# Other visit sizes, an earlier end of the routed part and a spread-out combine in a fused attention and mixture-of-experts layer

### What is the reference?

```python
xn = layernorm(x)                                   # x: 4 x 2048 x 2048, float32
q, k = rope(xn @ Wq.T), rope(xn @ Wk.T); v = xn @ Wv.T
qf, kf = elu(q) + 1, elu(k) + 1                     # causal linear attention, 16 heads on 4 kv heads
att = (running_sum(kf (x) v) . qf) / (running_sum(kf) . qf + 1e-6)
shared = (silu(xn @ sw_gate) * (xn @ sw_up)) @ sw_down          # inner width 5632
top_w, top_i = top_k(softmax(xn @ router_w.T), 2)               # 8 experts, 2 for each token
routed = sum over the 2 experts of top_w * ((silu(xn @ w_gate[e]) * (xn @ w_up[e])) @ w_down[e])  # 1408
out = x + att @ Wo.T + routed + sigmoid(xn @ shared_gate_w) * shared
```

### What was edited?

VSIZE gets 7 visits of 240 to 360 slots and 7 of up to 128 (2728 slots in all, 2800 before; 25 blocks of 128, 26 before), in another order. The routed part ends twelve shared steps from the end, not nine, and the gathers and combines are spread one by one over those twelve. The attention scores step "as" is put ahead of the stream's step, not behind it. The down projections wait for each of their three weight pieces where it is first used, not for all at their start. The result staging has 3 buffers, not 4.

```diff
--- before.py
+++ after.py
@@ -24,7 +24,7 @@
 
 
 
-VSIZE = [336, 336, 312, 296, 256, 256, 256, 256, 112, 104, 104, 80, 48, 48]
+VSIZE = [360, 352, 320, 264, 256, 256, 240, 128, 128, 128, 120, 72, 56, 48]
 VM = max(VSIZE)
 NV = len(VSIZE)
 VSUB = [(n + 127) // 128 for n in VSIZE]
@@ -75,8 +75,10 @@
 NIDX = NGU + NDA + 4
 ABSENT = 64
 
-ORDER = [0, 1, 2, 3, 8, 4, 9, 5, 10, 6, 11, 7, 12, 13]
+ORDER = [0, 1, 2, 3, 7, 4, 8, 5, 9, 6, 10, 11, 12, 13]
 EARLY = 3
+
+TAIL = 12
 
 
 def make_schedule():
@@ -109,6 +111,9 @@
     ropes = [("ro", batch, i) for batch in range(1, 6) for i in range(8)]
     turn = 0
     for i in range(len(stream) + 5):
+        attention = attention_step(turn) if i >= 27 else []
+        if ("as", turn, 0) in attention:
+            main.append(attention.pop(0))
         if i < len(stream):
             main.append(stream[i])
         if 3 <= i < len(ropes) + 3:
@@ -123,8 +128,8 @@
                 main.append(("sb", k - 1, 0))
             if k <= 14:
                 main.append(("sa", k, 0))
+        main += attention
         if i >= 27:
-            main += attention_step(turn)
             turn += 1
     while turn < 34:
         main += attention_step(turn)
@@ -161,13 +166,13 @@
     visits = []
     for k in range(EARLY, NV):
         visits += routed(k)
-    order += merge(shared[:-9], visits)
-    for k, step in enumerate(shared[-9:]):
+    order += merge(shared[:-TAIL], visits)
+    for k, step in enumerate(shared[-TAIL:]):
         order.append(step)
-        if 4 <= k < 8:
-            order += [("gy", 2 * k - 8, 0), ("gy", 2 * k - 7, 0)]
-        if 2 <= k < 6:
-            order += [("cb", 2 * k - 4, 0), ("cb", 2 * k - 3, 0)]
+        if 4 <= k < 11:
+            order += [("gy", k - 3, 0)] if k > 4 else [("gy", 0, 0), ("gy", 1, 0)]
+        if 2 <= k < 10:
+            order.append(("cb", k - 2, 0))
     return order
 
 
@@ -371,7 +376,7 @@
     OA = nc.alloc_sbuf_tensor("OA", [128, TCH * DM], F32)
     OAB = OA.bitcast(BF16)
     OAI = OA.bitcast(I32)
-    VB = nc.alloc_sbuf_tensor("VB", [128, ICH * VM + IFCH * HP + 48 + NXR * DM + 4 * 1024], BF16)
+    VB = nc.alloc_sbuf_tensor("VB", [128, ICH * VM + IFCH * HP + 24 + NXR * DM + 3 * 1024], BF16)
     VBF = VB.bitcast(F32)
     GSR = nc.alloc_sbuf_tensor("GSR", [128, 2 * VM], F32)
     MASK = nc.alloc_sbuf_tensor("MASK", [128, 128], F32)
@@ -439,7 +444,7 @@
 
 
     XR0, HR0 = 0, ICH * VM
-    XROW0 = HR0 + IFCH * HP + 48
+    XROW0 = HR0 + IFCH * HP + 24
     YST0 = XROW0 + NXR * DM
 
     def xpre(k):
@@ -452,7 +457,7 @@
         return VB[:, XROW0 + (k % NXR) * DM:XROW0 + (k % NXR + 1) * DM]
 
     def yst(k):
-        return VBF[:, YST0 // 2 + (k % 4) * 512:YST0 // 2 + (k % 4 + 1) * 512]
+        return VBF[:, YST0 // 2 + (k % 3) * 512:YST0 // 2 + (k % 3 + 1) * 512]
 
     def yrow(k):
         return VBF[:, (k % 4) * DM:(k % 4 + 1) * DM]
@@ -531,7 +536,7 @@
         s_grp, s_gated = sem("groups_mm"), sem("small_gates")
         s_free = [sem("bank%d_emptied" % i) for i in range(8)]
         s_xrow = [sem("x_row%d_loaded" % i) for i in range(NXR)]
-        s_yst = [sem("y_store%d_done" % i) for i in range(4)]
+        s_yst = [sem("y_store%d_done" % i) for i in range(3)]
         s_yg, s_cb = [sem("y_gather%d_done" % i) for i in range(4)], sem("combined")
         s_out = sem("stored")
 
@@ -746,11 +751,10 @@
             def routed_down(n, j, b):
                 sub = b % 4
                 p = PIECE0[POS[("rd", j, b - sub)]]
-                if sub == 0:
-                    for k in range(3):
-                        loaded(t, p + k)
                 bank_free(t, n, 0)
                 for i in range(IFCH):
+                    if sub == 0 and i % 4 == 0:
+                        loaded(t, p + i // 4)
                     if b == 0 and i == 0:
                         h_emptied(j, PARTS[j][-3])
                     if b == 0 and i in PARTS[j][-2:]:
@@ -774,12 +778,12 @@
                         ins.then_inc(s_grp, 1)
 
             def shared_down(n, u, ft, p):
-                for k in range(3):
-                    loaded(t, p + k)
                 for ctg in range(4):
                     for k in range(2):
                         bank_free(t, n, 2 * ctg + k)
                     for i in range(IFCH):
+                        if ctg == 0 and i % 4 == 0:
+                            loaded(t, p + i // 4)
                         if ft == 0 and ctg == 0 and (i == 0 or i == IFCH - 1):
                             emptied(t, POS[("sg", u, max(i, IFCH - 2))], 3)
                         for k in range(2):
@@ -1248,8 +1252,8 @@
             def routed_y(n, j, b):
                 y, bank = YORD[("rd", j, b)], FILL[n][0][0]
                 s.wait_ge(s_grp, GROUP0[n] + 1)
-                if y >= 4:
-                    s.wait_ge(s_yst[y % 4], 16 * (y // 4))
+                if y >= 3:
+                    s.wait_ge(s_yst[y % 3], 16 * (y // 3))
                 s.copy(yst(y), PS[bank][:, :]).then_inc(s_free[bank], 1)
 
             def shared_silu(n, u, i):
@@ -1369,8 +1373,8 @@
             def gather_y(ct):
                 if ct == 0:
                     g.wait_ge(s_grp, GROUP0[ROUTED_END + 1])
-                    for k in range(4):
-                        g.wait_ge(s_yst[k], 16 * ((len(YORD) - k + 3) // 4))
+                    for k in range(3):
+                        g.wait_ge(s_yst[k], 16 * ((len(YORD) - k + 2) // 3))
                 for k in range(2):
                     r = 2 * ct + k
                     if r >= 4:
@@ -1428,7 +1432,7 @@
                 row = YROW[j] + 128 * sub
                 emptied(sy, n, 0)
                 sy.dma_start(d_y[row:row + rows, ft * 512:(ft + 1) * 512],
-                             yst(y)[0:rows, :]).then_inc(s_yst[y % 4], 16)
+                             yst(y)[0:rows, :]).then_inc(s_yst[y % 3], 16)
 
             def x_back():
                 emptied(sy, POS[("af", 31, 0)], 0)
```

### Where does the old version spend its time?

How to read it: one execution, slowest core, us unless ns; L and a number is a source line. 1 busy time by engine, 2 the same in 40 slices (tenths; PEclk the granted TensorE clock), 3 DMA queues, 4 the chain that set the end, 5 groups by cost and what they waited for, 6 DMA issues and landing times.

```text
span 2336.9 us, 34300 instructions; the slowest of 8 cores (2248.6 to 2336.9 us)
## 1 busy us (share of the span) xinstructions
PE 2126.2 (91%) x13396; PEld 1159.7 (50%) x13396; DVE 562.5 (24%) x1127; ACT 300.5 (13%) x529; POOL 659.9 (28%) x729
## 2 busy tenths in 40 slices
PE   6989998888899999997999899878998999988988
PEld 5534554455454455444654456344654456444433
DVE  7643344346111110001210011111100122100253
ACT  3222232213100000100001010000011000100100
POOL 1033222222221222234222432134223422345230
PEclk9999999999999999999999899989999999988999
DMA  9806777788898799615995399726995499522994
GB/s 271 198 7 108 118 135 150 131 134 148 219 149 159 136 172 158 124 32 95 162 169 114 65 158 172 134 40 112 172 164 106 86 177 167 105 41 46 205 279 138
DMA packets 124291, 318.77 MB, mean 136 GB/s; under 512 B 42216, under 2 KB 43000, under 8 KB 119016
## 3 DMA queue, kind: packets, MB, share of 16 engines
q0 software_dynamic: 102400, 259.60, 65.2%
q1 hardware_dynamic: 21736, 56.98, 7.2%
HBM read 723.14 MB, written 35.86 MB: 325 GB/s over the span
## 4 chain that ended last, share of the span: by engine, by line
PE 77%; DMA 9%; issue 4%; DVE 4%; another core or an unknown queue 2%; DVEq 1%; POOL 1%; ACT 0%; SPq 0%; POOLq 0%; ACTq 0%
PE ps L771 26%; PE ps L735 15%; PE ps L787 12%; PE ps L758 9%; PE ps L605 6%; PE ps L708 4%; DMA RING<-wo_fq 3%; DMA RING<-sw_down_b 2%; DMA VB<-y_slots,YSLOT 2%; DMA VB<-x_prefix 1%; PE pt L720 1%; DMA RC<-route_const 1%; PE ps L619 1%; DVE BN L834 1%
## 5 line engine op out<-in xcount | busy, mean ns | idle before, releaser
L771 PE MATMUL ps<-XN,RING 128*128 128x512 bf16 x2816 | 630.1, 385 | 17.9 <-issue 9.4
L1313 POOL DMA_INDIRECT RING<-w_gate_up,IDX x308 | 309.4, 1004 | 704.7 <-PE ps L771 182.7
L735 PE MATMUL ps<-VB,RING 128*128 128x256 bf16 (+7 forms) x4928 | 453.0, 252 | 45.9 <-issue 41.5
L771 PEld LDWEIGHTS ps<-XN,RING 128*128 128x128 bf16 x2816 | 278.0, 99 | 358.5 <-issue 41.7
L735 PEld LDWEIGHTS ps<-VB,RING 128*128 128x128 bf16 x4928 | 365.6, 99 | 135.6 <-issue 54.3
L787 PE MATMUL ps<-RING,A 128*128 128x512 bf16 x1408 | 320.8, 391 | 41.7 <-DMA RING<-sw_down_b 24.8
L758 PE MATMUL ps<-RING,VB 128*128 128x512 bf16 x1144 | 265.2, 385 | 1.2 <-DVE VB L1108 0.7
L787 PEld LDWEIGHTS ps<-RING,A 128*128 128x128 bf16 x1408 | 140.4, 100 | 218.5 <-issue 63.6
L1121 DVE TENSOR_TENSOR A<-A,ps 128x512 bf16<-128x512 f32 x88 | 60.5, 687 | 602.6 <-PE ps L771 524.5
L1313 POOL DMA_INDIRECT RING<-w_down_a,IDX x112 | 112.1, 1001 | 259.2 <-PE ps L771 55.7
L758 PEld LDWEIGHTS ps<-RING,VB 128*128 128x128 bf16 x1144 | 111.0, 99 | 128.7 <-issue 9.4
(11 more groups left out here) (162 smaller groups left out, 1123.4 us busy)
## 6 DMA issues: line engine op xcount, KB each, us to landing
RING<-sw_gate_up POOLq DMA_DIRECT2D x88, 512.0 KB
OA<-x_main SPq DMA_DIRECT2D x16, 1024.0 KB, 15.0
y_slots<-VB SPq DMA_DIRECT2D x64, 256.0 KB
RING<-sw_down_a POOLq DMA_DIRECT2D x32, 512.0 KB
VB<-x_prefix SPq DMA_DIRECT2D x8, 1024.0 KB, 15.0
RING<-wq_oc POOLq DMA_DIRECT2D x16, 512.0 KB
RING<-wo_fq POOLq DMA_DIRECT2D x16, 512.0 KB
out<-OA SPq DMA_DIRECT2D x32, 256.0 KB, 2.2
```

Source lines behind the costliest of these rows:

```text
L735: ins = t.matmul(PS[bank][:, col:col + nt], piece(p + k)[:, ic * 128:(ic + 1) * 128], VB[:, XR0 + ic * VM:XR0 + ic * VM + nt], start=(ic = ...
L771: ins = t.matmul(PS[FILL[n][2 * tt + half][0]][:, :], piece(p + half)[:, ic * 128:(ic + 1) * 128], XN[:, ic * NT + tt * 512:ic * NT + tt * ...
L1313: g.indirect_dma_start(piece(n, width), None, src.ap(), bass.IndirectOffsetOnAxis(ap=IDX[:, col:col + 1], axis=0), bounds_check=last, oob_ ...
```

### How long did it take before?

| what | before |
|---|---|
| median of 3 runs | 2338.63 us |
| the profiled execution's own time | 2338.58 us |
| its span (core 7, the slowest), mean granted TensorE clock | 2336.9 us, 0.966 |
| spans of cores 0 to 7 | 2274.4, 2248.6, 2262.8, 2284.6, 2289.3, 2279.0, 2311.9, 2336.9 us |
| TensorE matmul busy, core 7 | 2126.2 us (91%) |
| VectorE, ScalarE, GpSimd busy | 562.5, 300.5, 659.9 us |
| moved by DMA, core 7 and each of cores 0 to 5 | 318.77 MB |
| moved by DMA, core 6 | 336.05 MB |
| core 7, 1600 to 1720 us | 171 GB/s in its second half, DMA share 1.04, TensorE busy 60.00 of 60 us |
| core 7, 2020 to 2080 us | 34 GB/s, DMA share 0.18, TensorE busy 50.00 of 60 us |

### What was expected?

TensorE was taken to bound the kernel, busy 2126.2 of 2336.9 us, with DMA close behind. From 2338 us, 56 were saved and 23 given back by filled small visits: 2305 us, range 2262 to 2365.

### What happened to the run time?

Change in run time: +3.3%.

The changed kernel takes 2399.01 us (median of 10 runs, 2381.56 to 2588.03) where the kernel before takes 2323.85 (median of 10 runs, 2301.94 to 2449.8): a ratio of 1.0329, 95% interval 1.0273 to 1.0386. It is slower by 3.3%.

The account below looks back on a forecast made before the run.

Parts of the forecast that it names:

- The eighth expert goes to two visits of 128: With only 7 large visits, each core gathers at least one more set of weights, 17.3 MB, or 101 us of DMA.
- Each filled small visit costs 10 to 15 us: At small visits DMA outlasts TensorE's 82 us; two or three on the slowest core give 23 us back after the relief.
- the relief at the end: An amount taken off the cost of the filled small visits to reach 23 us; its own size was not given.
- the ring of weight pieces: The ring of 11 pieces was taken to hide only about 30 us of a small visit's weight loading.
- one window of one core (48.36 busy us against 54.50): Before the change, core 6 at a 128-slot visit showed DMA full and TensorE busy 48.36 us of 60, core 7 54.50.
- 33 us from the scores, the waits by piece and the spread tail: TensorE waits saved: 12 us at the scores, 8 at the down steps, 13 before the last down steps.
- 23 us from fewer slots and blocks: TensorE work saved: 12 us for 72 gate-and-up slots, 10 us for one block's down steps, 1 us for two transposes.
- The strongest way to the other side, 2390 us: Four small visits filled, the shared-expert stretch bound by DMA, 300 us where about 200 are free; slower by over 2%: 0.15.
- The start of the sum, 2338 us: The time of the kernel before, from which the forecast subtracted its gains and to which it added its costs.

### Why was the prediction wrong?

The forecast was 2305 us, range 2262 to 2365, most likely within 2%; measured were 2399.01 us and a ratio of 1.0329. **The main cause of the loss: with seven large visits in place of eight, the eighth expert's weights move from a large visit, where they cost next to nothing, to a small one of 128 slots, and most cores fill two more small visits, each of which loads a further 17.3 MB. In each of the three TensorE has too little work to wait the weights out, and each costs about 40 us.** In the old kernel, two more such loads alone gave 1.0286 (1.0161 to 1.0411); in the new one, with all weights of the small visits left out, the cores took 123 us less on average; the new kernel with the old sizes put back, whose eighth set falls in a large visit, took only 18 us longer than that one, and 20 us of fewer matmuls account for it; against the kernel before it took 0.9879 (0.9699 to 1.0059). (A filled visit is one that gets tokens; an empty one loads no weights.)

- *The eighth expert goes to two visits of 128, and two or three small visits are filled on the slowest core.* Right: 352.71 MB and not 318.77 is ten sets for eight, seven large visits and three small ones. The third held only a spill: 8 slots more in the fourth and 16 in the seventh visit took it away on every core but one (335.63 MB), and the spans were 40 us shorter on average, in one execution.
- *Each filled small visit costs 10 to 15 us, less the relief at the end, 23 us in all.* This is the step that failed, and what missed was the size. It was too small by three times: 39 us a set in the old kernel (73 us over 1.875 sets), 43 us in the new one (123 over 2.875). The slowest core filled three small visits, and the new sizes alone, against the old ones in the same new kernel, made the spans 105 us longer on average, slots saved included; without these, the loads of the small visits come to about 125 us where the sum had 23. With 123 in its place the sum gives 2338 - 56 + 123 = 2405 us. The prediction had most of the pieces. A set is 101 us of DMA at 171 GB/s, and the visit with its share of shared steps was put at 82 us of TensorE. The schedule has six or seven pieces of 0.52 MB for shared steps among a small visit's, which is, as an estimate, about 20 us more of DMA; that leaves about 40 us. The prediction took off 30 us for the ring of weight pieces, and the measured 39 to 43 leave hardly anything of that credit. Why is not shown: no run varied the ring. That the large visits on both sides keep the DMA engines at a share of 1.04 would be a reason, but with the visits in another order a filled small visit behind an empty one (share 0.21) still had TensorE stand for 24.4 of 120 us, as against 25.2. And it judged from one window of one core (48.36 busy us against 54.50), which shows the idle time of 60 us only; 120 to 180 us hold a whole stall.
- *The lower clock had no term.* The 13336 matmuls of core 7 took 2131.4 us with the small visits' weights and 2086.7 without, at mean clocks of 0.947 and 0.974. The stalls are broken into waits of 1.4 to 2.1 us on average, 3.2 at the longest, and in their windows the granted clock was a mix of the 1.2 and 2.4 GHz levels, 0.81 to 0.89 of full speed on average. So about two fifths of the added time is seen as slower work and not as idle time. Whether it lengthened the kernel is not shown: where the DMA engines are full, faster matmuls would have waited longer for the same bytes. The Trainium skill (TensorE: Matmul & The Clock Gate, Part 1) says that the throttled state is the default and that activity releases it; the windows agree, 1.00 where TensorE worked all 60 us and 0.68 to 0.89 where it stood between pieces.
- *33 us from the scores, the waits by piece and the spread tail.* About right as a sum: with the old sizes kept and these parts changed the gain was 28 us by the ratio of 0.9879, with an interval from 70 us gained to 14 lost, and 30 us in the mean of the spans. By the waits of core 0, 20.3 to 9.4 us at the scores (12 forecast), 38.3 to 14.4 at the down steps (8 forecast), 6.2 to none at the last steps. Of what the down steps gained, part came back before other steps: over all cores TensorE's waits for DMA fell by 9 us, from 57.2 to 48.5. In the tail of core 7, the kernel before and then the one after, TensorE worked 97.22 of the last 117 us and 148.60 of the last 153:

```profile
2220.00:2337.00 117.00, 97.22 (x430) 42.72 (x428) 52.65 (x48) 1.41 (x3) 18.54 (x19) 0.92 0.71 208
```

```profile
2220.00:2373.00 153.00, 148.60 (x689) 67.16 (x687) 67.47 (x59) 6.57 (x11) 30.42 (x28) 1.00 0.70 190
```

- *23 us from fewer slots and blocks.* Nearly right in TensorE's work: on cores 1 to 3, at mean clocks of 0.979 to 0.984, the new sizes without the small visits' weights took 434.7 us of gate-and-up matmuls, 255.7 of down and 31 of transposes, the old sizes in the new kernel 443.5, 266.0 and 32 to 33: 20 us less. In the kernel after it isn't seen: core 7 was busy for 2131.4 us and 2126.2 before: the slower clock took back more than the slots gave.
- *The strongest way to the other side, 2390 us.* It named the right mechanism, bound by DMA where small visits are filled, but put it at four small visits; three filled ones, the upper end of the likeliest case, were enough for 2399 us. The 200 us of free DMA time that it counted lie in other stretches: in the last four visits the DMA engines moved 43 to 48 GB/s while around the filled small ones they were full. Moving the filled ones apart and later, at the same 352.71 MB, gave back only about 14 us, 1.027 of the kernel before in place of 1.033, and that rests on a single execution of the kernel before.
- *The start of the sum, 2338 us.* It was the median of three runs; ten gave 2323.85, so 15 us of the forecast were too high from the start, against the direction of the miss.

### What carries over to other kernels?

When a schedule's sizes decide which loads happen, count the loads for the real data before the slots, and where each falls: here the new sizes saved 20 us of matmuls, put the eighth set of weights into a small visit and added two sets of 17.3 MB, one of them for a spill of a few tokens. Price a load where it falls, by its time at the full rate, with all other loads of that stretch, less the compute merged with it there: the same set cost next to nothing in a large visit and 39 to 43 us in a small one, whatever the mean DMA share says (0.73 before). Do not take a prefetch buffer off that price unless a run shows its credit; here it wasn't seen, not even in the one visit that had nearly idle DMA engines ahead of it (share 0.21). When compute stands in short waits, expect its busy time to grow too (2086.7 to 2131.4 us for the same matmuls), and don't read that growth as a cause of its own before a run parts it from the waits.

### What did the runs show of the hardware?

Core 6, with ten sets of weights in both kernels, took 2320.2 us and not 2346.7 when 24 slots more took a set from the other six cores that had ten. The Trainium skill (HBM Reference, Specifications) says that the two cores of a domain share its bandwidth, which would explain it; core 1, with nine sets in both, showed no gain beyond its own scatter, and no run here loaded one core of a pair alone, so it stays open. A full DMA side looked much the same in each kernel: a share of 1.03 to 1.06 and mostly 164 to 188 GB/s landing, at which TensorE could be at work all 60 us or 37.5 of 60. The share says that the engines are full, not that anybody waits.
